# Cross attention over the 400-key tail, unrolled: scores two steps ahead, the first context work between query products, all probability copies on ScalarE, weight splits moved behind the attention

### What does this kernel compute?

```python
xn = layer_norm(x, gamma)
ctx = layer_norm(context, ctx_gamma)
q = (xn @ Wq).reshape(b, n, heads, dim_head).transpose(0, 2, 1, 3) * scale
kv = ctx @ Wkv
k, v = (kv[..., :dim_head], kv[..., dim_head:])
sim = jnp.einsum('bhid,bjd->bhij', q, k)
sim = jnp.where((mask == 0)[:, None, None, :], -jnp.inf, sim)
attn = jax.nn.softmax(sim, axis=-1)
out = jnp.einsum('bhij,bjd->bhid', attn, v)
out = out.transpose(0, 2, 1, 3).reshape(b, n, heads * dim_head)
out = out @ Wout
h = xn @ Wff1
ff_inner = Wff2.shape[0]
a, gate = (h[..., :ff_inner], h[..., ff_inner:])
out = out + jax.nn.silu(gate) * a @ Wff2
```

### What does the change do?

The tail path gets code of its own, `attend_short` on TensorE, ScalarE and VectorE and `context_short` on SyncE, written out for all 16 batches (128 steps `g`, `STEPS = 8 * B`) with waits on constants. In it:

- TensorE issues scores(g + 2) before turn_p(g) and values(g - 1); VectorE's maximum(g + 2) and ScalarE's exp(g + 1) follow. Pieces have fixed steps: context transposes at j = 0 and 2, halves of `O` at j = 1 and 5, mask row at 3, keys at 4, values at 6.
- ScalarE makes all copies to `PT`. 
- `SHARED` is replaced by fixed banks (5, 6 and 7) with a semaphore for each use. 
- In the values of keys the stationary operand is 128 columns wide (it was 100).
- The mask flag is made before the first query product's low parts and read at n = 1, so that the branch lies between query products 7 and 8 and SyncE can load the context from then on. The context of batch 0 is normalised, transposed and projected between products 8 to 15.
- GpSimd splits blocks 2 and 3 after batches 0 and 1 as `o_norm` comes, and blocks 4 to 7 after `o_norm` of the last batch.
- TensorE no longer waits for `x_attended`. ScalarE issues the loads of mask and key weights without waiting for `x`, and scales tile 0 before it copies the query weights.

```diff
-        before_x = 8
+        before_x = 6
+        STEPS = 8 * B
@@ tensor
+                def values_of_keys(b):
+                    x_wait(pe, "mask_copied", b + 1)
+                    for u in range(TAIL_TILES):
+                        ins = product(psum[:, 5, u * XD:(u + 1) * XD],
+                                      [(cut(cT, lambda x: x[:, k, u * R:u * R + P]), cut(wv, lambda x: x[:, k, :]))
+                                       for k in range(KC)])
+                    ins.then_inc(XN["v_mm"], 1)
...
+                def values(g):
+                    b, j = divmod(g, 8)
+                    if j == 0:
+                        x_wait(pe, "v_copied", b + 1)
+                        x_wait(pe, "o_norm", b)
+                    x_wait(pe, "p_copied", g + 1)
...
+                for n in range(8, 12):
+                    query(n)
+                turn_ctx(0, 0)
+                turn_ctx(0, 1)
+                query(12)
+                turn_ctx(0, 2)
+                turn_ctx(0, 3)
+                mask_row(0)
+                query(13)
+                keys(0)
+                query(14)
+                values_of_keys(0)
+                query(15)
+                pe.wait_ge(q_lo, 14)
+                scores(0)
+                scores(1)
+                pe.wait_ge(q_lo, 16)
+                for g in range(STEPS):
+                    b, j = divmod(g, 8)
+                    if g + 2 < STEPS:
+                        scores(g + 2)
+                    turn_p(g)
+                    if g:
+                        values(g - 1)
...
             with pe.If(head_rows_used < 1):
-                attend(TAIL_TILES)
-
-
-            pe.wait_ge(x_attended, 1)
+                attend_short()
@@ scalar
-            act.wait_ge(x_loaded[HT - 1], 16)
...
+                for g in range(STEPS):
+                    b, j = divmod(g, 8)
+                    if g + 1 < STEPS:
+                        exp(g + 1)
+                    copy_p(g)
@@ vector
+                def maximum(g):
...
+                    x_wait(dve, "s_mm", g + 1)
+                    x_wait(dve, "p_turned", max(g - 1, 0))
...
+                for g in range(STEPS):
+                    b, j = divmod(g, 8)
+                    if j == 5 and b + 1 < B:
+                        keys_low(b + 1)
+                    if g + 2 < STEPS:
+                        maximum(g + 2)
+                    if j == 0:
+                        if b:
+                            out_normed(b - 1)
+                        if b + 1 < B:
+                            ctx_normed(b + 1, 2)
+                            ctx_normed(b + 1, 3)
+                    if j in (1, 3) and b + 1 < B:
+                        ctx_low(b + 1, j - 1)
+                        ctx_low(b + 1, j)
+                    if j in (2, 6) and b:
+                        out_low(b - 1, j // 6)
+                    if j == 4:
+                        steps = norms(b + 2) if b + 2 < B else iter(())
+                    if j >= 4:
+                        some(steps, 1)
+                    if j == 7:
+                        if b + 2 < B:
+                            ctx_normed(b + 2, 0)
+                            ctx_normed(b + 2, 1)
+                        inverse_sums(b)
@@ sync
             sp.wait_ge(flag_ready, 1)
-            sp.wait_ge(z_turned, T)
             head_rows_used = sp.value_load(flag[0:1, 0:1], min_val=0, max_val=1)
@@ gpsimd
-                    if e < before_x:
-                        x_wait(pool, "o_norm", 2 * (e - 2) + 1)
+                    if e < 8:
+                        x_wait(pool, "o_norm", e - 1 if e < 4 else B)
```

More of the change, by code:

```diff
@@ L662, in _ @@
                     .then_inc(q_ready, 1)
+            for t in range(HT):
+                turn_z(t)
+            for n in range(8):
+                query(n)
+                if n == 0:
+                    pe.wait_ge(flag_part, 1)
+                    pe.matmul(FLAG, ones[0:B, :], small[0:B, 152:153], start=True, stop=True).then_inc(XN["shared_ready"], 1)
                 if 3 <= n < 7:
                     turn_z(n + 1)
[L665 to L668 removed]
             def attend(nkt):
@@ L1263, in _ @@
                 ins.then_inc(q_hi, 1)
+            scaled(0)
+            weight_hi(0)
+            for t in range(1, HT):
+                scaled(t)
+                turned_z(t - 1)
+            turned_z(HT - 1)
+            for n in range(8):
+                query(n)
                 if n == 0:
@@ L1354, in _ @@
             with act.If(head_rows_used > 0):
+                for n in range(8, 16):
+                    query(n)
                 attend(FULL_TILES)
             with act.If(head_rows_used < 1):
-                attend(TAIL_TILES)
+                attend_short()
             for i in range(4):
@@ L1708, in kv_weights @@
                 c.link(ins)
-                yield
                 for i in range(2):
@@ L1754, in _ @@
                 ins.then_inc(q_lo, 1)
-            assert all(next(x, "none") == "none" for x in (second, first_masks, weights))
+            c = piece()
+            run(z_norms(c, 0))
+            dve.wait_ge(gamma_loaded, 16)
+            for t in range(HT):
+                centred(t)
+            first_masks(c)
+            for t in range(HT):
+                low(t)
+            second = z_norms(c, 1)
+            for n in range(8):
+                if n < 3:
+                    some(second, 3 if n == 2 else 1)
+                if 2 <= n < 6:
+                    centred(n + 2)
+                if 4 <= n < 8:
+                    low(n)
+                if n == 1:
+                    x_wait(dve, "shared_ready", 1)
+                    dve.tensor_scalar(flag[:], FLAG, 0.5, None, ALU.is_gt).then_inc(XN["shared_free"], 1)
+                    x_wait(dve, "shared_free", 1)
+                    finished(flag_ready)
+                if n == 7:
+                    kv_weights(c)
+                query(n)
+            dve.wait_ge(cols_loaded, 16 * 8)
+            c.link(dve.tensor_scalar(cols[:, C_OMR:C_OMR + 8], cols[:, C_MUR:C_MUR + 8], -1.0, 1.0, ALU.mult, ALU.add))
             close(c)
```

309 lines of the change are left out of this document (255 added, 54 removed).

### What did one profiled run look like?

The page is one execution under the profiler, slowest core; times in us unless marked ns, Lnnn a source line. Parts: engine busy times, 40 slices in busy tenths (PEclk is TensorE's granted clock), DMA queues, the critical chain, the costliest instruction groups (busy, mean ns, idle before and its releaser), DMA issues.

```text
span 1649.0 us, 29288 instructions
## 1 busy us (share of the span) xinstructions
PE 1392.4 (84%) x10825; PEld 833.9 (51%) x10924; DVE 962.0 (58%) x2335; ACT 531.3 (32%) x1087; POOL 488.9 (30%) x424
## 2 busy tenths in 40 slices
PE   4868989888988999999979777759577798879898
PEld 2347767666766444444435445334243544455554
DVE  5668787778774233340156657493777455675762
ACT  4435454445454322200023315132221332333331
POOL 2002210221000044454424420213723008997300
PEclk9979898889898999999989888969888798979999
DMA  5012122211120011131100200210411000110001
GB/s 168 27 62 72 53 71 78 71 52 45 52 98 1 0 51 51 51 90 51 51 26 3 71 33 2 68 35 27 128 58 51 1 1 28 53 64 16 1 14 39
DMA packets 50403, 78.84 MB, mean 48 GB/s; under 512 B 13808, under 2 KB 14320, under 8 KB 50304
## 3 DMA queue, kind: packets, MB, share of 16 engines
q1 hardware_dynamic: 47296, 70.83, 13.1%
q0 software_dynamic: 1920, 6.29, 1.3%
q10 hardware_dynamic: 1088, 0.37, 0.1%
HBM read 75.38 MB, written 2.10 MB: 47 GB/s over the span
## 4 chain that ended last, share of the span: by engine, by line
PE 65%; DVE 22%; issue 6%; ACT 3%; DMA 1%; DVEq 1%; POOL 1%; SPq 0%; ACTq 0%; POOLq 0%
PE psum L631 42%; PE psum L834 8%; PE psum L1140 3%; PE psum L747 3%; PE psum L640 3%; DVE big L1819 2%; DVE big L1666 2%; PE psum L736 2%; DVE stats L1656 2%; DVE big L1831 1%; DVE o_mem L2204 1%; PE psum L1128 1%; DVE o_mem L1866 1%; PE psum L794 1%; PE psum L723 1%
## 5 line engine op out<-in xcount | busy, mean ns | idle before, releaser
L2485 POOL TENSOR_TENSOR ring_hi<-stage,small 128x512 bf16<-128x512 f32 x128 | 139.1, 1097 | 752.1 <-PE psum L631 356.5
L631 PE MATMUL psum<-y_mem,ring_hi 128*128 128x512 bf16 x867 | 267.7, 388 | 22.0 <-DVE small L2274 9.4
L631 PE MATMUL psum<-ring_hi,y_mem 128*128 128x512 bf16 x560 | 169.5, 391 | 6.5 <-DVE ring_lo L2112 3.9
L631 PE MATMUL psum<-y_mem,ring_lo 128*128 128x512 bf16 x443 | 171.7, 388 | 0.4
L631 PEld LDWEIGHTS psum<-y_mem,ring_hi 128*128 (+1 forms) x896 | 88.1, 100 | 125.0 <-issue 28.0
L631 PE MATMUL psum<-ring_lo,y_mem 128*128 128x512 bf16 x344 | 116.2, 387 | 8.8 <-ACT ring_hi L1527 4.4
L1310 ACT ACTIVATE big<-big,side 128x400 f32<-128x400 f32 x128 | 80.2, 627 | 125.0 <-DVE side L1822 124.9
L1225 ACT ACTIVATE big<-psum 128x400 bf16<-128x400 f32 (+3 forms) x168 | 86.2, 530 | 96.9 <-PE psum L631 52.8
L640 PE MATMUL psum<-ident,big 100*128 100x100 f32 (+1 forms) x416 | 65.5, 311 | 60.1 <-DVE big L1666 38.6
L2488 POOL TENSOR_TENSOR ring_lo<-stage,ring_hi 128x512 bf16<-128x512 f32 x96 | 115.3, 1201 | 0.0
L631 PEld LDWEIGHTS psum<-ring_hi,y_mem 128*128 128x128 bf16 x576 | 57.8, 100 | 84.9 <-issue 12.0
(11 more groups left out here) (255 smaller groups left out, 2892.6 us busy)
## 6 DMA issues: line engine op xcount, KB each, us to landing
big<-in_ctx_dram SPq DMA_DIRECT2D x64, 200.0 KB
stage<-in_L_xattn_Wff_dram SPq DMA_DIRECT2D x12, 1024.0 KB, 5.5
ybuf<-in_L_ffn_W_fc_dram SPq DMA_DIRECT2D x16, 256.0 KB, 2.7
ybuf<-in_L_ffn_W_proj_dram SPq DMA_DIRECT2D x16, 256.0 KB, 2.9
stage<-in_L_ffn_W_fc_dram SPq DMA_DIRECT2D x4, 1024.0 KB, 5.3
stage<-in_L_ffn_W_proj_dram SPq DMA_DIRECT2D x4, 1024.0 KB, 5.1
stage<-in_L_xattn_Wout_dram SPq DMA_DIRECT2D x3, 1024.0 KB, 5.4
stage<-in_L_attn_W_qkv_dram SPq DMA_DIRECT2D x3, 1024.0 KB, 5.4
```

The source lines that it names most:

```text
L631: ins = pe.matmul(bank, l, r, start=n == 0, stop=n == len(passes) - 1)
L2485: pool.tensor_tensor(hi[:, k], src[:, k], zero, ALU.add).then_inc(pool_part, 1)
```

### How fast was the old version?

| | us |
|---|---|
| median of 3 runs | 1655.91 (1646.97 to 1656.03) |
| the profiled execution | 1650.79 |
| its span, first to last instruction | 1649.0 |
| outside the span | 1.8 |
| mean granted TensorE clock of the span | 0.913 |

### Did it help?

The edit saved 6.1% of the run time.

| | before | after |
|---|---|---|
| median of the runs (4 each), us | 1655.4 | **1553.24** |
| lowest to highest, us | 1646.97 to 1656.03 | 1546.87 to 1557.52 |
| ratio, 95% interval | | 0.9391, 0.9346 to 0.9435 |
| profiled execution, us (span) | 1650.79 (1649.0) | 1546.87 (1545.0) |

The changed kernel is 6.1% faster. The forecast was 1554, its range 1528 to 1592.

What follows compares the result with a forecast made beforehand. TensorE, 84% busy, bounds the kernel, with waits in the attention. 1650.8 - 81.6 (attention 415.6 to 334.0, batches of 20.8) - 13.9 (start) - 5.4 (end) - 1 (clock) = 1548.9; median 5.1 higher: 1554 us, range 1528 to 1592.

Steps and rivals of the forecast that it cites:

- TensorE's own need of 19.6 us: Attention loop: TensorE's work in one batch if nothing makes it wait, summed from its timeline, 19.6 us of 24.24.
- I keep 46, between them: Values of keys: a pair of 128-column load and product stays at 46 ns; bounds +0.44 and -0.9 us a batch.
- A wait of 1.2 us at the end of a batch: Batch end: TensorE waits for VectorE's `o_norm`, ready at 5.7 us against 4.7 needed; about 1.2 us with handovers.
- Splits, 2 x 4.17: Attention loop: two of six GpSimd weight splits stay, each costing 54.70 - 50.53 = 4.17 us; 8.3 us together.
- The start: Before the loop: first transposes of `P` move from 108.28 to 94.4, saving 13.9 us, with estimated waits inside.
- The end: Between last product with V and feed-forward: 2.3 us instead of 7.67, saving 5.4 us.
- Four splits behind the attention cost nothing: Feed-forward: blocks 4 to 7, about 9.2 us each, finish 37 us in, before needed; cost nothing, without cover up to 37.
- the chain through scores two steps ahead: Attention loop: scores, maximum, exp and transposes get two steps, at least 3.2 us, so TensorE's wait for them goes.
- hidden: Attention loop: ScalarE's four added copies, at most 0.69 us each, bring it to 16.0 us, below TensorE, so cost nothing.
- A: Rival: hand-overs between engines still bind, a batch stays at 24.24 us, total 1606; chance 0.15.
- B: Rival: TensorE's bound is reached, no batch-end wait and fast weight loads, 18.9 us a batch, total 1526; chance 0.12.
- C: Rival: slower, as straight code must be fetched; at 2.45 us a stop 5 us a batch, total 1632; chance 0.03.

Runs made afterwards that it cites:

- fastest kernel: The kernel of run 10, built on the changed kernel with splits still behind the attention: 1527.39 us, ratio 0.9240 to the kernel before.
- Run 2: Changed kernel with the values-of-keys products back on weights of 100 columns instead of 128: 1558.61 us.
- run 8: Two separate edits of the changed kernel: next batch's statistics begun one step sooner, 1546.28 us; scaling of `O` put before the maximum at step 0, 1549.77 us.
- run 10: Changed kernel with both edits of run 8, first scores ahead of the last query product and batch 1's statistics between query pieces: 1527.39 us.
- run 1: Changed kernel with its six GpSimd weight splits spread over the attention loop again: 1552.72 us.
- run 7: Kernel before the change with four of its six GpSimd weight splits moved out of the attention loop to behind it: 1652.71 us.
- run 5: Changed kernel with every second copy of turned probabilities on VectorE, right behind the maximum of its step: 1585.08 us.
- run 4: Changed kernel with every second copy of turned probabilities back on VectorE, at the end of its step: 1654.77 us.
- run 3: Changed kernel with scores and maximum one step ahead instead of two: 1571.90 us.

### Why was the prediction right, and where it wasn't?

The number was right within 1 us, from terms that miss by more and cancel; that it is so close is luck.

- *TensorE's own need of 19.6 us* was too high by 0.6 to 0.8. The fastest kernel needs 19.00. The term that failed is the new operation: "I keep 46, between them". It was 29 ns, near the lower bound of half the columns (28). Run 2 gives 0.60 us a batch for it. The Trainium skill (TensorE: Matmul & The Clock Gate, section Weight-path perf modes) has fast weight load on when the number of weights is 128 and the type is not fp32, and had leaned to that side; the run agrees in the direction.
- *A wait of 1.2 us at the end of a batch* was right in place and too small in size: 20.60 - 19.00 = 1.6. Each edit of run 8 takes away a part (1.1 and 0.56), and both together in run 10 all of it, by VectorE's order alone; that shows its cause.
- *Together* they gave 20.8, and it was 20.60.
- *Splits, 2 x 4.17* failed: they cost 0 (run 1). The step that failed is the reading of 54.70 - 50.53 as a price of the split itself. The size was sound for the old kernel (3.5 in run 7), but the same rows say what it is made of: TensorE's busy time differs by 48.89 - 45.39 = 3.50 us at clocks of 0.91 and 0.97, its idle time by 0.67. It is paid where TensorE's clock falls more for the split's delays (run 7), and in the changed loop the clock stays at 1.00.
- *The start* was right in its sum (94.10 against 94.4), again by terms that cancel: product 8 began at 53.81 and not at 56.3, since the branch held TensorE for 1.54 us only, and the first context transposes waited 7.30 us and not 4.5. And the estimate ended there. Behind it came a wait of 3.6 us for the context of batch 1 and 17 us at half clock; the fastest kernel does the same stretch 8.1 us sooner. Nothing in my sum stood for that, and the free splits paid for it: 334.0 - 8.3 - 15 x 0.2 + 8 = 330.7, and 330.1 was measured.
- *The end*, 1.9 against 2.3 us, and at full clock; right.
- *Four splits behind the attention cost nothing* held in the profiled execution and isn't safe: four other kernels lost 14 to 21 us of VectorE there, and TensorE 7.73 to 14.31. I had looked at whether the blocks are done in time, not at what VectorE does beside them.

The largest fault isn't in a number. I named the chain through scores two steps ahead as what frees TensorE, and called the copies "hidden". Taken back alone, the look-ahead costs 0.98 us a batch; the copies cost 7.1, all that the change had won. They are that dear at the end of VectorE's step, and 2.5 right behind the maximum (run 5), because the new order of VectorE fills steps 6 to 0 with root, normalisations, inverse sums and scaling, and a copy behind these makes TensorE wait long enough for its clock to fall. Added alone to the old kernel they bring 2.0 us a batch. The parts don't add up: each is worth what the others leave to wait for.

Of the rivals, A (24.24 a batch) lies between run 4 (27.67) and run 5 (23.07); this kernel is under both. B's 18.9 is what the loop can do (19.00), reached by the fastest kernel. C didn't happen: no mid batch shows a stop for instructions, and straight code of all 16 batches took 20.60 a batch with a scatter of 0.02 among those in the middle. The Trainium skill (Advanced Engine Details and Errata, section ISA Cache) gives cache lines of 256 instructions, and only two of them; that this should cost time here isn't borne out.

### What carries over to other kernels?

Look for the busiest few microseconds of the engine that feeds TensorE, not for its share of the whole: VectorE had a tenth of a batch free in the fastest kernel and a quarter in the one with shared copies (17.09 of 19.00 us busy, 19.75 of 27.19), and one copy behind a full stretch made TensorE wait 2.71 us, more than all the look-ahead gave (0.98). A wait of some 2.7 us once a batch is paid twice, since the clock falls after it. And before a price that was read in a loop is carried to another one, look at the clock beside it: a split cost some 4 us in the old loop, where TensorE's clock fell with it, and nothing to 0.7 us in the new ones, where it stayed up.

### What did the runs show of the hardware?

**VectorE beside GpSimd.** A subtraction of two operands in the SBUF (128 x 512 in fp32) takes 0.69 us alone. Beside GpSimd's splits, which read the SBUF without a pause, two of them took 2.4 to 3.2 us in some traces, with GpSimd's steps stretched as well, and 15.25, 20.81, 20.81 and 22.23 us in four others (runs 7, 4 and both of 8), with GpSimd's steps at their full speed and VectorE's end 1.2 us behind GpSimd's. The Trainium skill (SBUF — State Buffer, section Summary: rules for kernel authors) says that a VectorE instruction with two inputs in the SBUF and a GpSimd instruction that reads it exclude each other, "the second one to issue **fully blocks** until the first finishes". The traces agree with the exclusion. But VectorE was held not for one GpSimd instruction of about 1.1 us but until a series of 13 to 19 of them had ended. What decides between the two ways is open; no run here changes it by itself. Subtractions with one operand in the PSUM (L2218) took 691 ns in the mean of 32 in the trace with the 22.23 us too.

**Weights of 100 and 128 columns.** With 64 columns moved in bf16, a pair of load and product takes 46 ns at 100 columns and 29 ns at 128. Wider weights, whose last 28 columns are zeros or belong to the next tile, are the cheaper ones.

**The clock.** TensorE's clock fell to half behind waits of 2.71 us (run 4), and at the start behind one of 2.93 us in the changed kernel and one of 3.76 in the fastest (0.54 us for the scores of 93.72 and 96.64); the wait of 3.62 at the start came when it was low already. For short waits the rows don't give a limit: in run 5 it fell behind 0.76 and 0.62 close together in one batch and stayed up in the batch before, with the same two. It didn't fall in the batch of the changed kernel with waits of 0.50 and 0.58, nor in one of run 3 whose transposes of `P` waited 0.25, 0.34 and 0.79.
